# Attention layer 1 on eight cores: split sums of e replaced by unsplit fp32 sums in four column groups

## The edit

`h_st` holds h in fp32 with 32 columns a key tile, and e is no longer split. The matmuls of three key tiles write to the PSUM partitions 0 to 31, 32 to 63 and 64 to 95 of the one bank, so that three partial sums of the same quantity stand there; their weights lie in three column groups of TensorE. GpSimd adds the two tiles of each pair into `s2`, VectorE adds some of these by twos into `s4`, and a matmul of ones with such a sum writes the softmax sum, 32 times over, to partitions 96 to 127. The sums are made in groups of 1 to 6 pairs (`WGROUPS`, 18 groups, 50 rounds of up to four matmuls), at the last pair of a group; the row tiles, half of which stood between the two halves of the sums before, all stand ahead of them. The ring of e grows from 6 to 10. The three partial sums are added by the widening matmul, whose weights are stacked three times.

```diff
--- before.py
+++ after.py
@@ -50,7 +50,8 @@
...
 SKEW = 20
-WRING = 6
+WRING = 10
+SRING = 6
 XT_FIRST = 6
...
@@ -72,6 +73,19 @@
...
+def groups_of(i):
+    cuts = {0: [0, 5, 6, 12, SECOND, NW], NOWN - 1: [0, 4, 8, 12, 14, NW]}.get(i, [0, 4, 8, 11, NW])
+    return [list(range(i * NW + a, i * NW + b)) for a, b in zip(cuts, cuts[1:])]
+WGROUPS = [group for i in range(NOWN) for group in groups_of(i)]
+ENDS = {group[-1]: g for g, group in enumerate(WGROUPS)}
+GROUP_OF = {w: g for g, group in enumerate(WGROUPS) for w in group}
+BLOCK_SUMMED = [ENDS[(i + 1) * NW - 1] + 1 for i in range(NOWN)]
+FIRST_SUMMED = ENDS[SECOND - 1] + 1
+DOUBLED = [group[2 * d - 2 * (len(group) // 3)] for group in WGROUPS for d in range(len(group) // 3)]
...
@@ -188,7 +200,7 @@
...
         plan("wact", w, "take_sums1", unit)
-    for stage, after in (("turn_l", 0), ("spread_l", 1), ("widen0", 4), ("widen1", 8)):
+    for stage, after in (("turn_l", 0), ("spread_l", 2), ("widen0", 4), ("widen1", 9)):
         plan("wtensor", w + after, stage, unit)
...
@@ -241,7 +251,7 @@
...
         ks = sb("k_stack", [P, N], F32R)
-        h_st = sb("h_st", [P, KT, HW], F32R)
+        h_st = sb("h_st", [P, KT, D])
         u_st = sb("u_st", [P, KT, P], F32R)
...
@@ -264,7 +274,8 @@
...
         w_u = sb("w_u", [P, CT, 2 * D])
-        w_o_sb = sb("w_o_sb", [2 * D, C])
+        w_o_sb = sb("w_o_sb", [XROWS, C])
+        ones = sb("ones", [P, D])
         gam = sb("gam", [P, 2])
...
@@ -286,14 +297,13 @@
...
             xt_hi = sb("xt_hi", [P, KT, C], F32R, layer0)
-        with ExitStack() as early:
-            e1 = sb("e1", [P, WRING, 2 * QB], stack=early)
-        p1_lo = sb("p1_lo", [P, WRING, 2 * QB], F32R)
-        p1_hi = sb("p1_hi", [P, WRING, 2 * QB], F32R)
-        xs = sb("xs", [HW, QB])
-        first_sums = y[0:HW, 1, :]
+        e1 = sb("e1", [P, WRING, 2 * QB])
+        s2 = sb("s2", [P, SRING, QB])
+        s4 = sb("s4", [P, 2, QB])
+        xs = sb("xs", [P, QB])
+        first_sums = y[:, 1, :]
         l_inv = sb("l_inv", [P, SUB])
-        x0n = sb("x0n", [2 * D, QB])
+        x0n = sb("x0n", [XROWS, QB])
...
@@ -430,10 +439,13 @@
...
             for w in range(NOWN * NW):
-                if WLO[w] == "pool":
-                    eng.wait_ge(hi1_ok[WHI[w]], nth(WHI, WHI[w], w))
-                    eng.tensor_tensor(p1_lo[:, w % WRING, :], e1[:, w % WRING, :],
-                                      p1_hi[:, w % WRING, :].bitcast(F32), ALU.subtract).then_inc(lo1_ok["pool"], 1)
+                eng.wait_ge(exp1_ok, w + 1)
+                if w >= SRING:
+                    eng.wait_ge(pv1_done, GROUP_OF[w - SRING] + 1)
+                    if w - SRING in DOUBLED or w - SRING - 1 in DOUBLED:
+                        eng.wait_ge(s4_ok, sum(d < w - SRING + 1 for d in DOUBLED))
+                eng.tensor_tensor(s2[:, w % SRING, :], e1[:, w % WRING, 0:QB], e1[:, w % WRING, QB:2 * QB], ALU.add)\
+                   .then_inc(s2_ok, 1)
...
@@ -602,41 +614,41 @@
...
-            def sums1(w, rows):
-                i, pair = divmod(w, NW)
-                if WHI[w] == "whole":
-                    eng.wait_ge(exp1_ok, w + 1)
-                else:
-                    eng.wait_ge(lo1_ok[WLO[w]], nth(WLO, WLO[w], w))
-                if w == 0:
+            def sums1(w):
+                g = ENDS[w]
+                group, i = WGROUPS[g], w // NW
+                eng.wait_ge(exp1_ok, w + 1)
+                if g == 0:
                     eng.wait_ge(gsum_ok, 2 * NOWN - 1)
-                if w == SECOND:
+                if group[0] == SECOND:
                     eng.wait_ge(first_taken, 1)
                     eng.wait_ge(h_ok, NBLK)
-                if pair == 0 and i:
+                if group[0] % NW == 0 and i:
                     eng.wait_ge(xs_ok, i)
-                for half in range(2):
-                    j = 2 * pair + half
-                    cols = slice(half * QB, (half + 1) * QB)
-                    first, last = j == 0 or w == SECOND and half == 0, j == KT - 1 or w == SECOND - 1 and half == 1
-                    if WHI[w] == "whole":
-                        mm = eng.matmul(acc[0:HW, 0, :], h_st[:, j, :].bitcast(F32), e1[:, w % WRING, cols],
-                                        start=first, stop=last)
-                    else:
-                        eng.matmul(acc[0:HW, 0, :], h_st[:, j, :], p1_hi[:, w % WRING, cols], start=first, stop=False)
-                        mm = eng.matmul(acc[0:HW, 0, :], h_st[:, j, :], p1_lo[:, w % WRING, cols], start=False,
-                                        stop=last)
-                    if half == 0:
-                        for row in rows:
-                            row_tile(row)
+                opens, closes = group[0] % NW == 0 or group[0] == SECOND, w % NW == NW - 1 or w == SECOND - 1
+                tiles = [(v, half) for v in group for half in range(2)]
+                pairs = [v for v in group if v not in DOUBLED and v - 1 not in DOUBLED]
+                sums = [(s2_ok, v + 1, s2[:, v % SRING, :]) for v in pairs]
+                sums += [(s4_ok, n + 1, s4[:, n % 2, :]) for n, v in enumerate(DOUBLED) if v in group]
+                assert len(sums) == (len(tiles) + 2) // 3
+                for n in range(0, len(tiles), 3):
+                    for place, (v, half) in enumerate(tiles[n:n + 3]):
+                        mm = eng.matmul(acc[place * D:(place + 1) * D, 0, :], h_st[:, (2 * v + half) % KT, :],
+                                        e1[:, v % WRING, half * QB:(half + 1) * QB], start=(opens and n == 0),
+                                        stop=(closes and n + 3 + place >= len(tiles)))
+                    if n // 3 < len(sums):
+                        signal, value, total = sums[n // 3]
+                        eng.wait_ge(signal, value)
+                        mm = eng.matmul(acc[XROWS:P, 0, :], ones[:, :], total, start=(opens and n == 0),
+                                        stop=(closes and n // 3 == len(sums) - 1))
                 mm.then_inc(pv1_done, 1)
...
                 for s in range(SUB):
-                    mm = eng.transpose(aux[0:HW, 0, s * P:(s + 1) * P], decay[:, s:s + 1].to_broadcast([P, HW]),
+                    mm = eng.transpose(aux[:, 0, s * P:(s + 1) * P], decay[:, s:s + 1].to_broadcast([P, P]),
                                        ident[:, :])
...
@@ -645,7 +657,8 @@
...
                 for s in range(SUB):
-                    mm = eng.transpose(aux[:, 0, s * HW:(s + 1) * HW], xs[:, s * P:(s + 1) * P], ident[0:HW, 0:HW])
+                    mm = eng.transpose(aux[:, 0, s * D:(s + 1) * D], xs[XROWS:P, s * P:(s + 1) * P],
+                                       ident[XROWS:P, XROWS:P])
                 mm.then_inc(l_turned, 1)
...
@@ -724,11 +737,12 @@
...
                 k += len(rows)
-                for row in rows[:len(rows) // 2]:
+                for row in rows:
                     row_tile(row)
...
                     stages[stage](unit)
-                sums1(w, rows[len(rows) // 2:])
+                if w in ENDS:
+                    sums1(w)
             last = LAYER1 + NOWN - 1
...
@@ -813,40 +827,36 @@
...
-            def h_hi(unit):
+            def h_take(unit):
                 eng.wait_ge(h_turned, stacked(unit))
                 eng.activation(h_st[:, unit * SUB:(unit + 1) * SUB, 0:D], h_bank(unit)[:, 0:SUB * D], ACT.Copy)\
-                   .then_inc(h_hi_ok, 1)
+                   .then_inc(h_ok, 1)
...
                 if w >= WRING:
-                    eng.wait_ge(pv1_done, w - WRING + 1)
+                    eng.wait_ge(pv1_done, GROUP_OF[w - WRING] + 1)
+                    eng.wait_ge(s2_ok, w - WRING + 1)
                 eng.activation(e1[:, w % WRING, :], wide[w % 2][:, :, :], ACT.Exp).then_inc(exp1_ok, 1)
-            def hi1(w):
-                if WHI[w] == "act":
-                    eng.wait_ge(exp1_ok, w + 1)
-                    eng.activation(p1_hi[:, w % WRING, :], e1[:, w % WRING, :], ACT.Copy).then_inc(hi1_ok["act"], 1)
...
             def take_first(unit):
-                eng.wait_ge(pv1_done, SECOND)
-                eng.activation(first_sums, acc[0:HW, 0, :], ACT.Copy).then_inc(first_taken, 1)
+                eng.wait_ge(pv1_done, FIRST_SUMMED)
+                eng.activation(first_sums, acc[:, 0, :], ACT.Copy).then_inc(first_taken, 1)
...
                 i = unit - LAYER1
-                eng.wait_ge(pv1_done, NW * (i + 1))
+                eng.wait_ge(pv1_done, BLOCK_SUMMED[i])
                 if i:
                     eng.wait_ge(x0_ok, i)
-                eng.activation(xs[:, :], acc[0:HW, 0, :], ACT.Copy).then_inc(xs_ok, 1)
+                eng.activation(xs[:, :], acc[:, 0, :], ACT.Copy).then_inc(xs_ok, 1)
...
                       "g_hi": g_hi, "f_hi": f_hi, "h_keep": h_keep,
-                      "h_hi": h_hi, "take_sums1": take_sums1, "decay": decay_of, "take_first": take_first}
```

(68 more changed lines are left out.)

## The program it belongs to

```python
# layer 0
q = einsum('dc,bcn->bdn', q_weight, xf)          # d = 32
k = einsum('dc,bcn->bdn', k_weight, xf)
v = einsum('oc,bcn->bon', v_weight, xf)          # 256 channels
attn = softmax(einsum('bdi,bdj->bij', q, k), axis=-1)
x = gamma[0] * einsum('bcj,bij->bci', v, attn) + x
# layer 1
f = einsum('bcn,oc->bon', xf, wf) + bf[:, None]  # 32 channels
g = einsum('bcn,oc->bon', xf, wg) + bg[:, None]
h = einsum('bcn,oc->bon', xf, wh) + bh[:, None]
attn = softmax(einsum('bcq,bck->bqk', f, g), axis=-1)
x0 = einsum('bck,bqk->bcq', h, attn)
v = einsum('bcn,oc->bon', x0, wv) + bv[:, None]
return v * gamma[0] + x
```

## The kernel as it stood

| | before |
|---|---|
| median of 3 runs | 657.06 us (656.81 to 657.41) |
| the profiled execution | 656.81 us |
| its spans, core by core | 645.0 to 655.0 us |
| mean granted TensorE clock by core | 0.965 to 0.977 |
| busy on the slowest core | PE 607.5 us (93%), ACT 514.0 (78%), DVE 489.7 (75%), POOL 449.3 (69%) |

### Its profile

The page is one execution under the profiler, slowest core; times in us unless marked ns, Lnnn a source line. Parts: engine busy times, 40 slices in busy tenths (PEclk is TensorE's granted clock), DMA queues, the critical chain, the costliest instruction groups (busy, mean ns, idle before and its releaser), DMA issues.

```text
span 655.0 us, 7606 instructions; the slowest of 8 cores (645.0 to 655.0 us)
## 1 busy us (share of the span) xinstructions
PE 607.5 (93%) x2447; PEld 424.1 (65%) x2447; DVE 489.7 (75%) x778; ACT 514.0 (78%) x1081; POOL 449.3 (69%) x318
## 2 busy tenths in 40 slices
PE   6998889999989999998999999999988999797996
PEld 3556667777767767775777776777665566464552
DVE  1997788887877778677788787487567887797544
ACT  1687888999889998879989978867678787476471
POOL 2900788876457877776878855766778899699381
PEclk7996899999999999999999999999979999899798
DMA  8900000000000000000000000000000000000001
GB/s 233 317 14 0 1 1 2 1 2 1 0 2 0 1 2 1 0 2 0 3 0 1 1 1 0 2 1 1 1 1 0 1 1 1 33 2 16 17 16 48
DMA packets 4999, 11.78 MB, mean 18 GB/s; under 512 B 800, under 2 KB 1120, under 8 KB 4448
## 3 DMA queue, kind: packets, MB, share of 16 engines
q1 hardware_dynamic: 4960, 11.31, 5.4%
HBM read 9.21 MB, written 2.10 MB: 17 GB/s over the span
## 4 chain that ended last, share of the span: by engine, by line
PE 67%; DVE 19%; ACT 8%; issue 4%; DMA 2%; SPq 0%; ACTq 0%
PE mx L487 11%; DVE negmax L924 8%; PE st L515 8%; PE acc_own L535 7%; PE acc_own L536 7%; PE acc_own L537 7%; PE acc L550 4%; PE acc L551 4%; ACT mx L759 3%; PE acc L627 3%; PE acc L628 2%; DVE p_hi L954 2%; DVE nm_cols L938 2%; PE acc L624 2%; ACT e_t L793 2%
## 5 line engine op out<-in xcount | busy, mean ns | idle before, releaser
L429 POOL TENSOR_TENSOR p_lo<-e_t,p_hi 128x512 fp32r<-128x512 f32 x227 | 290.4, 1295 | 153.0 <-DVE p_hi L954 76.2
L924 DVE TENSOR_REDUCE negmax<-mx 128x1 f32<-128x512 f32 x368 | 249.2, 686 | 102.6 <-PE mx L487 101.1
L759 ACT ACTIVATE mx<-mx,negmax 128x512 f32<-128x512 f32 x240 | 159.8, 666 | 46.7 <-DVE negmax L924 43.6
L793 ACT ACTIVATE e_t<-st 128x512 f32<-128x512 f32 x256 | 153.6, 601 | 21.6 <-PE st L515 20.6
L487 PE MATMUL mx<-k_stack,q_stack 96*128 96x512 f32 x368 | 153.5, 426 | 14.6 <-ACT mx L759 12.7
L435 POOL TENSOR_TENSOR p_lo<-e,p_hi 128x1024 fp32r<-128x1024 f32 x51 | 120.9, 2400 | 25.0 <-ACT p_hi L830 15.1
L487 PEld LDWEIGHTS mx<-k_stack,q_stack 96*128 96x128 f32 x368 | 70.6, 192 | 59.2 <-ACT mx L759 33.1
L954 DVE TENSOR_REDUCE p_hi<-e_t 128x512 fp32r<-128x512 f32 x159 | 107.2, 675 | 2.0 <-ACT e_t L793 2.0
L515 PE MATMUL st<-q_stack,k_stack 98*128 98x512 f32 x256 | 105.1, 412 | 3.4 <-ACT e_t L793 2.9
L535 PE MATMUL acc_own<-p_hi,xt_hi 128*128 128x512 f32 x256 | 106.2, 415 | 1.0 <-DVE y L977 1.0
L536 PE MATMUL acc_own<-p_hi,xt_lo 128*128 128x512 f32 x256 | 101.5, 397 | 0.0
(11 more groups left out here) (130 smaller groups left out, 727.3 us busy)
## 6 DMA issues: line engine op xcount, KB each, us to landing
xt_raw<-in_xt SPq DMA_DIRECT2D x4, 1024.0 KB, 14.6
x_own<-in_x SPq DMA_DIRECT2D x4, 512.0 KB, 12.7
x_oth<-in_x SPq DMA_DIRECT2D x4, 512.0 KB, 15.9
out<-y SPq DMA_DIRECT2D x8, 256.0 KB, 2.4
w_vn_sb<-in_w_vn SPq DMA_DIRECT2D x1, 256.0 KB, 5.1
w_v_sb<-in_w_v SPq DMA_DIRECT2D x1, 256.0 KB, 10.9
w_all_sb<-in_w_all SPq DMA_DIRECT2D x1, 128.0 KB, 2.3
w_fgh_sb<-in_w_fgh SPq DMA_DIRECT2D x1, 96.0 KB, 7.2
```

The lines of the kernel that those rows point to most:

```text
L429: eng.tensor_tensor(p_lo[:, t % RING, :], e_t[:, t % RING, :], p_hi[:, t % RING, :].bitcast(F32), ALU.subtract).then_inc(lo_ok["pool"], 1)
L759: eng.activation(row_bank(k), row_bank(k), ACT.Exp, bias=negmax[:, kind, s, c:c + 1], accum_out=lpart[:, kind, s, c:c + 1]).then_inc(rowsu ...
L793: eng.activation(e_t[:, t % RING, :], st[:, t % 2, :], ACT.Exp).then_inc(exp_ok, 1)
L924: eng.tensor_reduce(negmax[:, maxima_of(unit), s, c:c + 1], row_bank(k), AX.X, ALU.max, negate=True)\
```

## Forecast, written ahead of the run

The prediction took TensorE's time to set the end, with VectorE's row maxima sharing the limit before 612 us. It summed 657.1 - 21.4 (shorter sums) + 4 (bursts) = about 640 us, range 627 to 665.

## Measured

Run time went down by 0.77%.

| | before | after |
|---|---|---|
| median | 657.07 us | 652.6 us |
| lowest to highest | 656.68 to 658.95 us | 649.62 to 654.68 us |
| ratio of the times | | 0.9923, 95% interval 0.9897 to 0.995 |
| the profiled execution | 656.81 us | 650.14 us |
| its spans, core by core | 645.0 to 655.0 us | 640.0 to 648.4 us |

The kernel became faster by 4.5 us, where 17 were forecast. First the groups of the changed kernel in layer 1, 489 to 649 us (busy, mean ns | idle before). L637 and L643 are the sums and the ones, L499 the row tiles, L930 their maxima, L613 the scores, L447 GpSimd's additions, L1010 VectorE's.

What follows compares the result with a forecast made beforehand.

Steps and rivals of the forecast that it cites:

- What bounds layer 1: Layer 1: TensorE, busy 143.8 of the last 164 us, sets the end; before 612 us VectorE's row maxima share the limit.
- The price of a round: Layer 1's sums: four matmuls side by side cost one unsplit matmul, 0.86 us; 50 rounds cost 43.0 us, 21.4 less.
- The other side: Layer 1's sums: with strictly ordered starts only two column groups stream at once, 76.5 us, 12.1 more, so 662 us; slower 0.33.
- None of the other engines becomes the limit: Layer 1: ScalarE loses 40.0 us of copies, VectorE swaps 23.0 us for 14 half-size sums, GpSimd's work changes; none limits.
- The term of 4 us for the bursts: Layer 1: scores and row tiles wait during bursts of two to four rounds of sums; 4 us taken off the gain.
- The relief of GpSimd: Layer 1: GpSimd's 51 subtractions of 2.40 us become 64 additions of half the size, by estimate 1.2 us each.

## Review

### Why the prediction was right in its direction and wrong in its size

The forecast was 640 us from 657.1: 21.4 us less streaming on TensorE, 4 us given back. Measured were 652.6 us. The main cause of the missing gain is that the row maxima, which VectorE takes from the row tiles of the next block, became the limit: with maxima of half the length the changed kernel took 637.5 us, 15.1 us less, while the kernel before did not get faster by the same edit (what clouds that comparison stands in the first point).

- **What bounds layer 1.** The forecast put TensorE first and VectorE's row maxima beside it. For the kernel before this holds in part: with maxima of half the length (0.42 for 0.69 us) it took 661.6 for 657.3 us. As 6.2 us of that are a longer wait of VectorE for GpSimd, the length of the maxima was worth about 2 us, by this estimate 5 at most. But that wait for GpSimd held TensorE too, and the forecast did not have it.
- **The price of a round.** It was said that four matmuls in four column groups cost one unsplit matmul, 0.86 us. The trace shows this where the ones come in time: four first passes within 0.02 us, four second passes 0.43 to 0.46 us later. In some rounds the ones waited for their sum and made the round longer, so the sums stream 45.0 us in place of 64.4, where 43.0 were forecast. All of TensorE's streaming fell by 19.0 us, not by 21.4.
- **The other side.** It was feared that both passes of one matmul would go ahead of the next matmul's first, so that only two groups overlap, 662 us. The passes stand in the trace as four firsts and four seconds, so nothing of it came true.
- **None of the other engines becomes the limit: this step failed.** Measured by busy time it held (VectorE 96 of 160 us). But the sums now come in bursts, between which TensorE has only scores and row tiles, and it can write only two row tiles ahead of VectorE. The chain of waits in the middle of layer 1 has the maxima at 26.7% (21.4% before). With maxima of half the length their share fell to 3.6%, TensorE's wait ahead of row tiles from 8.9 to 2.6 us and its loss to half clock from 7.1 to 3.4 us. So the wait of TensorE and VectorE for each other over the row maxima took the gain; the shorter sums uncovered it, and the bursts made it longer.
- **The term of 4 us for the bursts: mis-sized.** TensorE waits 9.3 us more ahead of row tiles and scores (12.6 for 3.3), loses 2.7 us more to half clock, and has 7.3 us more in gaps, 5 of them at its 18 changes from wide matmuls to column groups and back (0.3 us each). That is 19.3 us in place of 4. With each pair summed by itself the waits and the clock gave 13.3 us back, but 14 more rounds and 46 more such changes cost 19.3 us, and the kernel took 653.8 us. Groups of at most two rounds took 653.0 us. With only the first block in small groups it took 649.8 us: the stretch with its first burst, which had run at half clock (granted 0.52 to 0.55), became 5.7 us faster, but others lost most of it again, and the gain over 652.6 us is within the spread of the runs.
- **The relief of GpSimd: right engine, not priced.** The forecast named the lighter work of GpSimd but gave it nothing. TensorE's waits ahead of matmuls other than row tiles and scores fell by 8.1 us. Four small subtractions of VectorE, made from the row maxima, fell by 7.1 us: they wait for GpSimd, and took 1.3, 0.2, 4.4 and 4.4 us on the slowest core before and 0.2, 0.5, 1.3 and 1.3 after. When GpSimd's work in the kernel before was made longer by cutting its instructions in halves (128 for 121 us), they rose by 7.4 us and the kernel to 666.0 us; and on two cores of one execution before, where one of them was 2.3 us shorter, the stretch around it was 4.9 us shorter. So of the small gain that was measured, a good part comes from GpSimd; how much exactly stays open, since no run shortened its work alone.

In sum, from the first exp of layer 1 to the end: 19.0 us won in streaming and 8.1 in other waits, 19.3 lost in waits ahead of row tiles and scores, gaps and clock; 7.8 us in all. The first exp came 2.1 us later, for a reason that stays open, and the median of the slowest core showed 4.5 us.

### What to carry to other kernels

When a change shortens the work of the engine that is busy most, read in the chain of waits which engine it hands over to, not the busy shares: here a partner at 60% busy took most of the gain, as the two alternate over two buffers. Collecting matmuls into bursts to fill column groups has three prices, to be put into the sum one by one: the change from wide matmuls to column groups and back at each burst (0.3 us here), the idle time of partners during a burst, and the clock behind the idle time. Check also that every operand of a round is there in time, since one late matmul makes the round longer: with groups of two rounds at most that cost 5.2 us of streaming.

### What the runs showed of the hardware

- Four unsplit fp32 matmuls of 128x32 by 128x512 in four column groups take 0.86 us together, as one of 65 columns did alone, if all four are ready. A fourth that comes late makes the round longer (50 rounds streamed 45.0 us, not 43.0).
- A VectorE operation with two inputs in SBUF, 128x4, took 0.17 us alone and up to 6.8 us beside GpSimd: it started within a row of seven GpSimd instructions of 1.3 us without a pause and ended within 0.03 us of the row's end. The Trainium skill ("SBUF — State Buffer", Who interferes with whom) says that such an operation and a GpSimd instruction that reads SBUF share an interface, and that the one issued later blocks until the other has finished. In the changed kernel the 1.26 us agree with it: the operation ended with the GpSimd instruction that ran, though the next one followed without a pause. In the kernel before it went over several instructions (4.4 us beside instructions of 2.4 us), and there one has to count the whole row; what decides between the two is not shown.
- The same wait has two values in one place of the changed kernel: VectorE's addition near 500 us, ahead of layer 1's last block of keys, took 1.1 us on five cores and 3.5 us on three, and on those the first eight pairs took 16.0 in place of 12.9 us. What decides between the two is not shown.
